# An attention and FFN layer on eight cores: paced weight loads, reordered copies, and earlier steps in the chain behind a block

**Trace summary.** How to read it: one execution, slowest core, us unless ns; L and a number is a source line. 1 busy time by engine, 2 the same in 40 slices (tenths; PEclk the granted TensorE clock), 3 DMA queues, 4 the chain that set the end, 5 groups by cost and what they waited for, 6 DMA issues and landing times.

```text
span 1763.4 us, 35770 instructions; the slowest of 8 cores (1731.2 to 1763.4 us)
## 1 busy us (share of the span) xinstructions
PE 1581.3 (90%) x11876; PEld 791.2 (45%) x11876; DVE 645.0 (37%) x913; ACT 1268.4 (72%) x1288; POOL 451.4 (26%) x453
## 2 busy tenths in 40 slices
PE   2998999999999998588889999999898888999997
PEld 1443544454554553233445545554344433444443
DVE  3894666354433663000632353221531122501001
ACT  3564888898998888699789988998687743441220
POOL 0653344233211334003401430004323003122101
PEclk9998999999999999899999999999899999999999
DMA  9969546898622456702436534446445367594411
GB/s 224 288 213 217 158 148 137 113 148 135 133 86 62 125 151 94 161 17 67 101 87 167 159 114 118 131 138 208 138 133 190 121 210 256 187 312 167 143 49 72
DMA packets 127195, 259.09 MB, mean 147 GB/s; under 512 B 29104, under 2 KB 72240, under 8 KB 121776
## 3 DMA queue, kind: packets, MB, share of 16 engines
q0 software_dynamic: 48944, 116.41, 29.2%
q1 hardware_dynamic: 78080, 140.39, 25.7%
HBM read 214.52 MB, written 77.73 MB: 166 GB/s over the span
## 4 chain that ended last, share of the span: by engine, by line
PE 66%; DMA 12%; DVE 7%; ACT 7%; issue 5%; SPq 1%; POOL 1%; DVEq 0%; ACTq 0%; POOLq 0%
PE ps L943 19%; PE ps L1010 18%; PE ps L1036 11%; PE ps L983 9%; ACT ring L1161 6%; PE ps L1080 3%; PE ps L933 3%; DMA wbuf<-wv 2%; DMA wbuf<-w1b_s 2%; DMA den<-pvcb 1%; DMA recb<-rec_s 1%; DMA sq_s<-attn_s 1%; DMA rec_s<-rec 1%; SPq L769 1%; DMA csn<-pre_s 1%
## 5 line engine op out<-in xcount | busy, mean ns | idle before, releaser
L1161 ACT ACTIVATE ring<-ps,negB_t 128x1024 bf16<-128x1024 f32 x1024 | 1098.8, 1116 | 170.7 <-PE ps L983 154.6
L1010 PE MATMUL ps<-ring,v_tm 64*65 64x512 bf16 x4096 | 632.8, 383 | 33.0 <-DVE pvcb L1392 32.0
L983 PE MATMUL ps<-qao,k_fm 64*128 64x512 bf16 x2048 | 420.1, 384 | 37.7 <-ACT ring L1161 34.8
L1010 PEld LDWEIGHTS ps<-ring,v_tm 64*65 64x65 bf16 x4096 | 248.7, 108 | 260.2 <-issue 139.0
L943 PE MATMUL ps<-k_fm,wbuf 64*128 64x512 bf16 x1376 | 203.4, 387 | 23.5 <-DVE k_fm L1278 11.8
L983 PEld LDWEIGHTS ps<-qao,k_fm 64*128 64x128 bf16 x2048 | 127.0, 95 | 166.4 <-issue 100.2
L1316 DVE COPY csn<-ps 128x1024 f32<-128x1024 f32 x48 | 58.8, 1225 | 306.9 <-PE ps L943 290.0
L642 POOL TENSOR_TENSOR sq_t<-stg 128x512 bf16<-128x512 bf16 x48 | 50.5, 1051 | 298.4 <-DVE stg L1222 295.4
L943 PEld LDWEIGHTS ps<-k_fm,wbuf 64*128 64x128 bf16 x1376 | 81.2, 95 | 97.5 <-issue 63.4
L512 POOL DMA_DIRECT2D wbuf<-w1b_s x48 | 25.9, 541 | 383.2 <-PE ps L943 347.4
L1209 DVE TENSOR_SCALAR rope_t<-ps,bkq_s 128x512 f32<-128x512 f32 x36 | 27.2, 755 | 166.3 <-PE ps L943 166.3
(11 more groups left out here) (169 smaller groups left out, 1755.8 us busy)
## 6 DMA issues: line engine op xcount, KB each, us to landing
wbuf<-w1b_s POOLq DMA_DIRECT2D x48, 512.0 KB, 5.1
pre_s<-csn SPq DMA_DIRECT2D x48, 512.0 KB, 6.1
lnT<-ln_s POOLq DMA_DIRECT2D x20, 1024.0 KB, 6.8
k_fm<-pre_s SPq DMA_DIRECT2D x27, 512.0 KB, 6.6
k_fm<-x SPq DMA_DIRECT2D x24, 512.0 KB, 11.8
csn<-pre_s SPq DMA_DIRECT2D x21, 512.0 KB, 6.7
csn<-csk SPq DMA_DIRECT2D x32, 256.0 KB, 4.0
csn<-snk SPq DMA_DIRECT2D x32, 256.0 KB, 4.8
```

The costliest lines, as they stand in the source:

```text
L983: last = tensor.matmul(ps[:, b:b + 512], k_fm[half, p * S + kc * 128:p * S + kc * 128 + 128], q_t[half, (j % 2) * 512:(j % 2) * 512 + 512] ...
L1010: last = tensor.matmul(pv_b[hh][0:65, :], v_tm[half, v0:v0 + 65], ring[half, r0:r0 + 512], start=(kc == 0 and k == 0), stop=(kc == KC - 1 ...
L1161: scalar.activation(ring[:, (n % RING) * 1024:(n % RING) * 1024 + 1024], ps[:, b:b + 1024], AF.Exp, bias=negB_t[:, p:p + 1], scale=0.125). ...
```

**Timings so far.**

| | before |
|---|---|
| median of 3 runs | 1762.64 us (1751.71 to 1921.18) |
| profiled execution: span of its slowest core | 1763.4 us |
| spans of its eight cores | 1731.2 to 1763.4 us |
| granted TensorE clock, mean by core | 0.971 to 0.980 |
| TensorE matmul busy | 1581.3 us (90%) |
| ScalarE busy | 1268.4 us (72%) |
| VectorE busy | 645.0 us (37%) |
| GpSimd busy | 451.4 us (26%) |
| DMA software queue / hardware queue | 116.41 / 140.39 MB |

**Reference program.**

```python
x = x + attn(layernorm(x))
x = x + ffn(layernorm(x))

def attn(x):                      # its own residual and norm inside
    q, k, v = split(x @ Wqkv + bqkv)        # 16 heads of 64
    q, k = rope(q), rope(k)
    w = softmax(q @ k.T / 8)
    h = x + (w @ v) @ Wo + bo
    return layernorm(h) * gamma + beta

def ffn(x):
    return gelu(x @ w1 + b1) @ w2 + b2      # 1024 -> 4096 -> 1024
```

**Patch.**

- Inside the list of items, an O item may start 30 steps behind the end of its query group's blocks instead of 38, and the double and single gaps between O items are placed otherwise.
- The lags of the block chain's events (B 1 to 6), in steps behind the block's end: (8, 14, 15, 19, 29, 31) becomes (5, 10, 11, 16, 23, 25), and for the last block of a query group (8, 11, 12, 15, 22, 24) becomes (5, 9, 10, 14, 19, 21).
- Around an O item, the events of its loads, norms and stores are moved by up to 7 steps; the transposes (TT) stand ahead of the value matmuls of their step.
- The rotation of an R item is split: its bias additions and one product at once, three products, the difference and the sum (E) at the end of the cycle, behind a block's copy if there is one. The softmax bound (N) of three of the four head groups comes one cycle later.
- GpSimd waits for the step's scores before each weight conversion; W2 conversions begin 8 cycles later. W0 is cut into four pieces with the vectors behind them, W2 into 32, each placed at steps of its own, W0 from about 100 steps earlier on.
- The loads of attention outputs (AT) and of FFN weights (WL) inside attention go from GpSimd's DMA queue to SyncE's.

```diff
@@ -76,8 +76,8 @@
     for c in range(1 + NBASE - ENDS[0], NSTEP // 8):
         first = 8 * c - 5
 
-        gap = 1 if o in (1, 2, 9, 10) else 2
-        if o < 12 and first >= done[o // 4] + 38 and c >= last_o + gap:
+        gap = 1 if o in (1, 3, 9, 11) else 2
+        if o < 12 and first >= done[o // 4] + 30 and c >= last_o + gap:
             cycles[c] = len(items)
             items.append(("O", None, o))
             at_o[o], last_o, o = c, c, o + 1
@@ -96,7 +96,7 @@
 LATER, CYCLES, INSIDE, REST = later_items()
 
 
-END_LAGS = [(8, 14, 15, 19, 29, 31), (8, 11, 12, 15, 22, 24)]
+END_LAGS = [(5, 10, 11, 16, 23, 25), (5, 9, 10, 14, 19, 21)]
 LAST_BLOCKS = [max(j for j, b in enumerate(BLOCKS) if b[1] == q) for q in range(4)]
 ITEMS += LATER
 
@@ -180,24 +180,28 @@
             ev.append(("Q", 0, 0))
     ev += [("D", it, 0) for it, at in moved if at >= 32]
     ev += [("G", it, 0) for it in late] + [("N", 0, 0)]
-    at, due, guard, rope, then = ENDS[0], {}, {}, [], {}
+    at, due, guard, rope, then, mid, rest = ENDS[0], {}, {}, [], {}, {}, []
     for c in sorted(CYCLES):
         first, i = 8 * c - 5, CYCLES[c]
         what, x = ITEMS[i][0], ITEMS[i][2]
         if what == "O":
-            for kind, n in (("X", -18), ("AT", -11), ("XA", -10), ("L1", 7), ("R2", 11),
-                            ("L2", 13), ("R3", 19), ("X1", 20), ("L3", 21), ("TT", 23)):
+            for kind, n in (("X", -22), ("XA", -14), ("AT", -11), ("L1", 7), ("R2", 8),
+                            ("L2", 9), ("R3", 12), ("X1", 14), ("L3", 14)):
                 then.setdefault(first + n, []).append((kind, x, 0))
+            mid.setdefault(first + 23, []).append(("TT", x, 0))
         else:
             then.setdefault(first + 6, []).append(("WL", x + 2, 0))
             then.setdefault(first + 9, []).append(("FS", x, 0))
     start = 8 * min(c for c in CYCLES if ITEMS[CYCLES[c]][0] == "F") - 5
     then.setdefault(start - 20, []).extend([("WL", 0, 0), ("WL", 1, 0)])
-    then.setdefault(8 * min(CYCLES) - 5 - 24, []).append(("W0", 0, 0))
+    for part in range(7):
+        then.setdefault(8 * (2 + NBASE - ENDS[0]) + 8 * part, []).append(("W0", part, 0))
     for o, n in ((12, -90), (13, -74), (14, -58)):
         then.setdefault(NSTEP + n, []).extend([("X", o, 0), ("XA", o, 0)])
     for r in range(4):
-        then.setdefault(KC * (BLOCKS.index((2 + r, 3)) + 1) + 7, []).append(("W2", r, 0))
+        for part in range(8):
+            then.setdefault(KC * (BLOCKS.index((2 + r, 3)) + 1) + 4 + 4 * part, []).append(
+                ("W2", r, part))
     for x, i in enumerate(range(INSIDE, REST)):
         f = ITEMS[i][2]
         then.setdefault(NSTEP + 8 + 4 * x, []).extend([("I", i, 9), ("WL", f + 2, 0)])
@@ -208,20 +212,21 @@
         j, kc = divmod(n, KC)
         if n < NSTEP:
             ev.append(("S", n, 0))
+            ev += mid.pop(n, [])
             if kc == 8 and j + 1 < len(BLOCKS):
                 ev.append(("Q", j + 1, 0))
         if t == 6:
             for it in due.pop(c, ()):
                 ev.append(("G", it, 0))
                 if it == GROUP_ITS[ITS[it][1]][-1]:
-                    guard.setdefault(c + 1, []).append(ITS[it][1])
+                    guard.setdefault(c + (1 if ITS[it][1] == 3 else 2), []).append(ITS[it][1])
         for it in [x for x, m in rope if m == n]:
             ev += [("K", it, 0), ("D", it, 0)]
 
         if t in (2, 6) and 13 <= c < 31:
             ev.append(("C", 2 * (c - 13) + (t == 6), 0))
-        if t == 3 and 53 <= c < 85:
-            ev.append(("C", c - 17, 0))
+        if t == 3 and 61 <= c < 93:
+            ev.append(("C", c - 25, 0))
         if c in CYCLES and t < 6:
             ev.append(("I", CYCLES[c], t))
         if t < 6 and n >= 3 and at < NBASE:
@@ -229,6 +234,7 @@
             if t == 5:
                 if ITEMS[at][0] == "R":
                     rope.append((ITEMS[at][2], n + 5))
+                    rest.append(at)
                     due.setdefault(c + 2, []).append(ITEMS[at][2])
                 at += 1
         steps, half = pv_steps(n)
@@ -242,8 +248,10 @@
         if t == 7:
             for g in guard.pop(c, ()):
                 ev.append(("N", g, 0))
+            ev += [("E", i, 0) for i in rest]
+            rest = []
         ev += then.pop(n, [])
-    assert at == NBASE and not due and not guard and not then
+    assert at == NBASE and not due and not guard and not then and not mid and not rest
     return ev
 
 
@@ -586,44 +594,44 @@
 
             load_wkq(0)
             load_wv(0)
+            step = 0
             for kind, i, k in SCHED:
+                if kind == "S":
+                    step = i + 1
                 if kind == "C":
+                    gpsimd.wait_ge(sb.h("scr"), step)
                     cast_weights(i)
                 if kind == "W0":
-                    gpsimd.wait_ge(sb.h("item"), NBASE)
-                    gpsimd.wait_ge(sb.h("evac"), NBASE)
-                    gpsimd.wait_ge(sb.h("nsq"), len(ITS))
-                    for par in range(2):
-                        gpsimd.wait_ge(sb.h("kq%d" % par), 128 * len(ITS) // 2)
-                    gpsimd.wait_ge(sb.h("scr"), 8 * KC)
-                    gpsimd.wait_ge(sb.h("pv"), PV_COUNT[8 * KC - 1])
-                    gpsimd.wait_ge(sb.h("wc0"), 64)
-                    gpsimd.dma_start(wo_t[:, :], wob_s).then_inc(sb.h("wol"), 16)
-                    for src, dst in ((bo_d, bo_t), (gam_d, gam_t[:, :]), (bet_d, bet_t[:, :])):
+                    gpsimd.wait_ge(sb.h("scr"), step)
+                    if i == 0:
+                        gpsimd.wait_ge(sb.h("item"), NBASE)
+                        gpsimd.wait_ge(sb.h("evac"), NBASE)
+                        gpsimd.wait_ge(sb.h("nsq"), len(ITS))
+                        for par in range(2):
+                            gpsimd.wait_ge(sb.h("kq%d" % par), 128 * len(ITS) // 2)
+                        gpsimd.wait_ge(sb.h("pv"), PV_COUNT[8 * KC - 1])
+                        gpsimd.wait_ge(sb.h("wc0"), 64)
+                    if i < 4:
+                        gpsimd.dma_start(
+                            wo_t[:, i * 2048:(i + 1) * 2048],
+                            wob_s[:, i * 2048:(i + 1) * 2048]).then_inc(sb.h("wol"), 16)
+                    else:
+                        src, dst = ((bo_d, bo_t), (gam_d, gam_t[:, :]), (bet_d, bet_t[:, :]))[i - 4]
                         gpsimd.dma_start(dst, src).then_inc(sb.h("vec"), 16)
                 if kind == "X":
                     load_x(i)
                 if kind == "XA":
                     add_x(i)
-                if kind == "AT":
-                    load_attn(gpsimd, i)
-                if kind == "WL" and i < 48:
-                    if i == 0:
-                        gpsimd.wait_ge(sb.h("wc1"), 512)
-                    if i >= 2:
-                        gpsimd.wait_ge(sb.h("item"), F_ITEM[i - 2] + 1)
-                    load_w1(gpsimd, i)
                 if kind == "W2":
                     j = BLOCKS.index((2 + i, 3))
-                    if i == 0:
+                    gpsimd.wait_ge(sb.h("scr"), min(step, NSTEP))
+                    if i == 0 and k == 0:
                         gpsimd.wait_ge(sb.h("wc2"), 512)
-                    gpsimd.wait_ge(sb.h("scr"), KC * (j + 1))
-                    gpsimd.wait_ge(sb.h("pv"), PV_COUNT[KC * (j + 1) - 1])
-                    for hc in (8 * i, 8 * i + 4):
-                        dst = (k_fm[:, (2 + i) * S:(3 + i) * S] if hc % 8 == 0 else
-                               v_tm[:, (2 + i) * KC * 130:(2 + i) * KC * 130 + 4096])
-                        gpsimd.dma_start(
-                            dst, w2b_s[:, hc * 1024:(hc + 4) * 1024]).then_inc(sb.h("w2l"), 16)
+                    if k == 0:
+                        gpsimd.wait_ge(sb.h("pv"), PV_COUNT[KC * (j + 1) - 1])
+                    gpsimd.dma_start(
+                        w2_at(8 * i + k), w2b_s[:, (8 * i + k) * 1024:(8 * i + k + 1) * 1024],
+                    ).then_inc(sb.h("w2l"), 16)
                 if kind == "K":
                     it = i
                     e = stg[:, (it % 2) * 1024:(it % 2) * 1024 + 512]
@@ -804,6 +812,14 @@
                             attns_r[64 * hh:64 * hh + 64, p, qi * 512:(qi + 1) * 512],
                             ao_t[:, hh * 512:hh * 512 + 512],
                         ).then_inc(sb.h("as"), 16)
+                if kind == "AT":
+                    load_attn(sync, i)
+                if kind == "WL" and i < 48:
+                    if i == 0:
+                        sync.wait_ge(sb.h("wc1"), 512)
+                    if i >= 2:
+                        sync.wait_ge(sb.h("item"), F_ITEM[i - 2] + 1)
+                    load_w1(sync, i)
                 if kind == "PL":
                     load_product(i)
                 if kind == "X1":
@@ -851,7 +867,7 @@
                 k = u if u < 12 else u - 12
                 tensor.wait_ge(sb.h("at%d" % (u % 2 + (u >= 12) * 2)), 16 * (k // 2 + 1))
```

(13 more changed lines are left out.)

**After the run.** The edit saved 2.8% of the run time.

The changed kernel takes 1707.49 us (1705.44 to 1709.84, 4 runs). Its ratio to the kernel before is 0.9717, 95% interval 0.9684 to 0.975: it is faster, by about 50 us.

A forecast was written before the change was run, and what follows sets the result against it. In attention, TensorE's interleaved work and ScalarE's exponentials take nearly equal time, so late DMAs or VectorE copies cost at once. Gains of 15, 8, 8, 5, 8 and 5 sum to 49 us: 1763 becomes 1714, 8 in 10 between 1684 and 1752.

The forecast's parts named there:

- the chain's lags: Block ends: reciprocal chain starts only 3 steps sooner, VectorE reaches its last product 6 sooner; no term in the sum.
- the way to 1800 us: Attention: chain's DMAs stay late, VectorE parked 3 steps longer in most blocks, TensorE stalls, clock falls; slower 0.09.
- The burst of conversions: Stretch 680 to 732 us: some 18 us lost to unpaced weight conversions; pacing should give back about 15.
- The copies at the block starts: TensorE's waits: 8 of 16 us back for eight accumulators' copies, 5 of 6.2 us for the softmax bound.
- the transposes' copy: TensorE's 20.0 us of waits for this copy, now a weighted sum earlier: 8 us back.
- the late stretch: 1200 to 1300 us, TensorE idle 12.3 us: loads off GpSimd's additions and W2 in pieces give 8 us for it all.
- The feared cost of the earlier square roots: ScalarE meets the square roots 3 to 7 steps sooner; named as possible added time, without a size.
- The tail: One more FFN item fits inside, so the tail loses one of 3.6 us and part of a weight wait: 5 us.

**Why the time came out near the forecast, though its largest loss was not in the sum.**

**The outcome.** The kernel went from about 1757 us (by the ratio) to 1707 us. Changes at four places took some 79 us out of attention: the pacing of the weight conversions, the copies at block starts, the O items' events and places, and the loads near the end. Some 34 us came in late in blocks, while the chain of the block before runs, and 31 of them are the cost of the chain's earlier events. With the chain's old lags alone put back, all else as changed, the kernel took 1679 to 1691 us, and eleven cycles (of eight steps each) late in blocks 1 to 5, 11 and 12 fell from 139.9 to 108.7 us; before the change they took 106.2. The forecast was 1714 us, with 49 us of gains and no loss. That the total came near it is luck: gains counted too small and a loss not counted cancelled.

**The step that failed: the chain's lags.** The forecast named the danger, VectorE standing at the chain's last product 6 steps sooner while the chain starts only 3 sooner, but gave it no term in the sum; it was the way to 1800 us only. It happened, and cost 31 us in those eleven cycles. In the changed kernel the denominators' DMA stands in SyncE's queue behind eight stores of a rotated tile, and the broadcast of the reciprocals behind eight more (start us, us):

```profile
252.18 3.68 SPq L777 DMA_DIRECT2D q_s<-stg  x8
...
255.96 1.16 SPq L794 DMA_DIRECT2D den<-pvcb  x1
...
261.13 0.20 DVE L1418 RECIPROCAL rec<-den 128x8 f32<-128x8 f32 x1 [5.04 <-DMA den<-pvcb]
...
261.41 0.34 SPq L797 DMA_DIRECT2D rec_s<-rec  x1
...
265.42 5.64 SPq L777 DMA_DIRECT2D k_fm<-stg  x8
...
266.47 0.82 PE L959 MATMUL ps<-k_fm,v_tm 64*128 64x512 bf16 x6 [1.08 <-DVE rope_t L1226]
...
271.22 0.48 SPq L804 DMA_DIRECT2D recb<-rec_s  x1
...
278.14 1.22 DVE L1423 TENSOR_TENSOR qao<-pvcb,recb 64x1024 bf16<-64x1024 f32 x1 [6.69 <-DMA recb<-rec_s]
```

VectorE is held 5.04 us at the reciprocal, the rotation behind it is late, and TensorE's next item waits for its evacuation; at the last product VectorE is held another 6.69 us. From 160 to 680 us VectorE waited 12.3 us ahead of the last product before the change, 69.0 us after it, 7.2 us with the old lags; TensorE waited 0, 22.8 and 0 us for the evacuation of rotated items. An event moved sooner in an in-order list did not make the DMA that it depends on land as much sooner: over the first eleven blocks the broadcast landed a median of 29.4 us behind the next block's first exponential in the changed kernel and 32.4 us with the old lags, 3 us sooner for a product 6 steps sooner. The clock had little part: the granted clock from 160 to 680 us was 0.97, and 0.98 before.

**The burst of conversions: right.** Some 15 us were forecast from pacing GpSimd's weight conversions, and the cycle at the start of block 14 gave 16.0. Before, GpSimd issued 14 conversions of W2 within 7 us at 681 us, the DMA engines were 0.96 busy, and the chain's DMAs for the denominators, the reciprocals and their broadcast took 43 us in all (start us, us):

```profile
683.31 15.38 DMA den<-pvcb
699.12 12.98 DMA rec_s<-rec
712.23 14.61 DMA recb<-rec_s
```

VectorE stood 23.1 us at the last product, and the copy of the next block's accumulators, for which TensorE waited 16.0 us, came behind it. With pacing and the split rotation alone in the kernel before, the cycle fell from 24.1 to 8.1 us (no projection item is left in that cycle, so the rotation has no part in it). Without the pacing, the changed kernel takes 1747.6 us: a burst then comes at 862 us and costs some 9 us just behind it, and 15 us more are lost over 100 us later, by a way that was not traced.

**The copies at the block starts: right in kind, too small.** The forecast had 8 us for TensorE's waits for the accumulators' copy and 5 for those for the softmax bound; the nine cycles where they fall gave 23.7. The rotation's rest behind the copy does it: these cycles took 107.0 us before, 84.0 us in the kernel before with pacing and the split rotation alone, and 83.3 us after the whole change, with the pacing or without it; with the old lags they took 83.7. The softmax bound's new place is not needed for it, since the cycle with the bound fell from 13.6 to 9.4 us with the old place as well. The terms were mis-sized: from 160 to 680 us TensorE waited 14.1 us for the copy and 6.2 for the bound before, and 0 and 1.8 us after, so that the wait for the copy went entirely, where the forecast took half. The other 5 us of the 23.7 were not traced.

**The O items and the last FFN loads: right in kind, too small by more than half.** The forecast had 8 us for the transposes' copy and 8 for the late stretch; the cycles of the O items became 25.6 us shorter and two late cycles 14.1. The first term was mis-sized: TensorE's wait for the transposes' copy fell from 20.0 to 0.2 us, all of it where 8 were taken. With the O items' events alone put back to their old steps it is 13.4 us, and those cycles take 478.0 us against 453.1, so the new steps are worth 24.9 us. The feared cost of the earlier square roots came, but small: between 815 and 1320 us ScalarE waited 4.0 us for VectorE's mean and variance, none before. It grows to 14.5 us with the O items at their old places, where those cycles take 11.4 us more. The 14.1 us came from the issue queue and the size of the W2 loads together: with attention and W1 loads issued by GpSimd again and W2 in loads of 1 MB again, the two cycles took 31.8 us, with the queue alone put back 22.1, with the size alone 17.8, as after the change.

The Trainium skill's page "DMA: Bandwidth & Descriptors", section "Issuing engines are not separate DMA queues", says that DMAs of all issuing engines run on the same 16 engines and that another engine saves only the issuing time. With both put back the trace agrees in the first: a W1 load lands in 9.80 us beside the W2 loads, against a median of 4.3 us in the changed kernel. In the second it shows more than the issuing time: that load stood behind about 7 us of work in GpSimd's order, from 1284.74 to 1291.80 us.

**The tail: about right on the median core.** Forecast 5 us, measured 344.5 to 339.6 us; on the slowest core of the two profiled executions it did not show (340.4 and 341.1). One FFN item more does fit inside attention, 44 instead of 43, as counted.

**What to carry to other kernels.**

When an event is moved sooner on an in-order engine, price the wait it moves ahead of the other work: ask when its DMA lands, and what that engine owes to TensorE meanwhile. Pace background transfers by the progress of the work: here a burst of large ones was paid by the DMAs that the chain waits for. When parts of a change act in different stretches, time each stretch by a regular instruction in it; one total hides a loss under the gains.

**What was not expected of the hardware.**

In the run with the O items' events at their old steps, VectorE's product of two 128x1024 f32 operands in SBUF took 3.18 us instead of 1.28 beside an addition of the same size on GpSimd, which itself took 3.32 instead of 2.35 us. The Trainium skill's "GPSIMD Engine Reference", section "1. Specifications", has the SBUF interfaces shared with VectorE, with contention for instructions of two SBUF inputs; the trace agrees, at these numbers.

The chain's small transfers depend on the rest of the traffic: the store of the reciprocals, 4 KB, took 17.39 us in the burst of conversions of the run without pacing, against a median of 2.3 us in the changed kernel, and the spread of the denominators lands in a median of 5.0 us in the first eleven blocks of the changed kernel against 2.2 over all 32.
